# Query-key product by one plain fp32 matmul per head and slice, in place of two fp32r matmuls of split operands

## Chip, cores and metric

The kernel runs on one NeuronCore of one Trainium2 chip. The metric is the device time of one execution in microseconds (us). All inputs and outputs are fp32. The five engines of the core are called PE (TensorE), DVE (VectorE), ACT (ScalarE), POOL (GpSimd) and SP (SyncE, which issues most DMAs here).

## What is computed

A relational graph layer (625 nodes, 512 features, 10000 edges, 8 relations) is followed by an attention layer whose keys and values are condensed to L = 100 slots. The part that matters here is the attention, with G = 8 groups of H = 16 heads of 128 dimensions:

```
q = (xn @ Wq_w + Wq_b).reshape(b, s, G, H, DQK)
kc = jnp.einsum('bsd,bsl->bld', k, w).reshape(b, L, G, DQK)
vc = jnp.einsum('bsd,bsl->bld', v, w).reshape(b, L, G, DV)
qk = jnp.einsum('bsghd,blgd->bghsl', q, kc) * (1.0 / DQK ** 0.5)
att = jax.nn.softmax(qk, axis=-1)
z = jnp.einsum('bghsl,blgd->bsghd', att, vc).reshape(b, s, G * H * DV)
zn = _l2norm(z, G * H * DV) * wz_g1
h1 = jax.nn.silu(zn @ wz_w1 + wz_b1)
```

## The kernel before

**Stages.** Up to about 550 us the kernel runs the graph layer. From there to about 605 us it makes the condensed keys `kf` (128 dimensions x 8 groups x 100) and values. Then come 32 units of 4 heads each, and a tail with the second feed-forward matrix.

**Precision.** The large products are made of three fp32r matmuls (`three`, L1214 to L1217): an operand is split into a high part (ACT copies it to a float32r tile, `hi`, L631) and a low part (DVE subtracts the high part from the source, `lo`, L836; POOL does so for weights). `three` adds high x high, high x low and low x high. Small products, transposes among them, are plain fp32 matmuls.

**The query side.** The queries are never formed. A unit first computes P = Wq times kf for its four heads (`queries(v, kb)`), one slice kb of 128 of the 512 features at a time, four slices; the scores of 125 nodes are then `three` of xn and P (`scores(j)`, five blocks). For P the keys lie in `kc` as high and low part side by side (2 x 100 columns), and the unit's weights (1 MB, `wq_raw`) are split into `wq_h` (one ACT copy of 128x2048) and `wq_l` (four POOL subtractions of 128x512). For each head and slice, L1392 multiplies `wq_h` with both parts of the keys (200 columns) and L1393 adds `wq_l` times the high part (100 columns). The result has two parts per head, that are added by ACT and DVE: `second_p` (L716) copies the second part out of the accumulator, `sum_p` (L1048) adds the first; then `hi_p` and `lo_p` split the sum into `p_h` and `p_l`. One slice takes two banks of the accumulator, and outside unit 0 all four slices use the same two, so each slice waits until `sum_p` of the one before is done.

**Order.** Each engine's order is written out by hand in its `unit_step`. On PE a unit v does, in this order: the five `scores`, the five transposes of the probabilities (`turn`, L1447), the four `queries` of unit v+1, the four `values` (attention times values), and between all these the sixteen steps `h1` of the first feed-forward product of unit v-1 (12 matmuls of 314 columns each). Unit 0 has no `h1`, since no unit is before it. `values(1)` writes banks 4 and 5, which the slices of P also use, and waits for the last `sum_p`. On POOL a unit does five `normalise`, the subtractions of `wq_l` and of the feed-forward weights `w_l` (`split_w1`), and four additions into `zacc`. ACT's `hi_z` computes the squares that feed `zacc`; the square of head h waits for the addition of head h-1.

**Start of unit 0.** `lm_done` is given by DVE when keys, values and the bias rows `bq` are ready; ACT's first `second_p`, the bias rows' round trip through memory and the loads `brow` and `wq_raw` of unit 1 wait for it.

Of the kernel before, what the change touches and what calls it, by code (L numbers as in the profile page):

```python
# [61 lines left out]
def build_layer(nc, x, src, dst, etype, w_rel_t, b_rel, cols, wk_t, w_kv, aw1, aw1_b, aw2, aw2_b, b_v,  # L62
# [16 lines left out]
    class Shelf:  # L79
# [16 lines left out]
    wq_raw = whole.put("wq_raw", [128, HU, D])  # L96
    w1_raw = whole.put("w1_raw", [128, HU, FH])
    kc = whole.put("kc", [128, G, 2, L], F32R)
# [95 lines left out]
    kf = lm.put("kf", [128, G, L])  # L194
# [6 lines left out]
    wq_h = att.put("wq_h", [128, HU, D], F32R)  # L201
    wq_l = att.put("wq_l", [128, HU, D], F32R)
# [5 lines left out]
    at_l = att.put("at_l", [L, HU, SPAD], F32R)  # L208
    z_at = att.at
# [8 lines left out]
    p_second = att.put("p_second", [128, UC])  # L218
    p_sum = att.put("p_sum", [128, UC])
# [21 lines left out]
    assert SPAD <= 2 * UC  # L241
# [14 lines left out]
        "kc_mm", "kf_ready", "kc_hi", "kc_lo", "vc_mm", "vf_ready", "vc_hi", "vc_lo", "bq_mm", "bq_ready",  # L256
        "bq_saved", "lm_done", "wq_in", "wq_hi", "wq_lo", "w1_in", "w1_hi", "w1_lo", "brow_in", "p_mm", "p_second", "p_sum", "p_hi",
# [6 lines left out]
    wr_in = [sem(f"wr_in{k}") for k in range(2)]  # L264
    brel_in = [sem(f"brel_in{k}") for k in range(2)]
# [47 lines left out]
    def p_banks(v, kb, part):  # L313


        at = 2 * (kb % 2) if first(v) else 4
        return ps[:, at:at + 2, 0:4 * L].rearrange("p c (h a l) -> p c h a l", h=2, a=2)[:, :, :, part, :]

    def by_head(t):

        return t.rearrange("p (c h l) -> p c h l", c=2, h=2)
# [13 lines left out]
    def _(sp):  # L335
# [21 lines left out]
        sp.dma_start(wq_raw[:, :, :].rearrange("p h d -> p (h d)"), wq_t[0]).then_inc(S["wq_in"], 16)  # L357
# [65 lines left out]
        def load_wq(v):  # L423

            sp.wait_ge(S["wq_lo"], HU * v)
            sp.wait_ge(S["wq_hi"], v)
            sp.dma_start(wq_raw[:, :, :].rearrange("p h d -> p (h d)"),
                         wq_t[bass.ds(v, 1)].rearrange("a p n -> p (a n)")).then_inc(S["wq_in"], 16)
# [38 lines left out]
    def _(pool):  # L467
# [85 lines left out]
        def split_wq(v, heads):  # L553
            pool.wait_ge(S["wq_hi"], v + 1)
            for h in heads:
                pool.tensor_tensor(wq_l[:, h, :], wq_raw[:, h, :], wq_h[:, h, :].bitcast(F32),  # L556
                                   ALU.subtract).then_inc(S["wq_lo"], 1)
# [12 lines left out]
        def unit_step(v, k):  # L570
# [18 lines left out]
            more = not final(v, U - 1)  # L589
# [39 lines left out]
    def _(act):  # L629
# [48 lines left out]
        def split_wq(v):  # L678
            act.wait_ge(S["wq_in"], 16 * (v + 1))
            if not first(v):  # L680
                act.wait_ge(S["p_mm"], KB * v)
            hi(wq_h[:, :, :], wq_raw[:, :, :], "wq_hi")


# [6 lines left out]
        split_wq(0)  # L691
# [9 lines left out]
        act.wait_ge(S["kf_ready"], 1)  # L701
        hi(kc[:, :, 0, :], kf[:, :, :], "kc_hi")
# [15 lines left out]
        def hi_p(v, kb):  # L718
            act.wait_ge(S["p_sum"], KB * v + kb + 1)
# [3 lines left out]
            hi(p_h[:, kb, :], p_sum[:, :], "p_hi")  # L723
# [10 lines left out]
        def unit_step(v, k):  # L734
# [36 lines left out]
            if more:  # L771
                split_wq(v + 1)
# [53 lines left out]
    def _(dve):  # L826
# [203 lines left out]
        dve.wait_ge(S["kc_hi"], 1)  # L1030
        lo(kc[:, :, 1, :], kf[:, :, :], kc[:, :, 0, :], "kc_lo")
# [6 lines left out]
        for n in ("kc_lo", "vc_lo", "bq_ready"):  # L1038
# [3 lines left out]
        def sum_p(v, kb):  # L1042

            dve.wait_ge(S["p_second"], KB * v + kb + 1)
            if kb > 0 or not first(v):

                dve.wait_ge(S["p_lo"], KB * v + kb)
            dve.tensor_tensor(by_head(p_sum[:, :]), p_banks(v, kb, 0), by_head(p_second[:, :]), ALU.add)\  # L1048
                .then_inc(S["p_sum"], 1)
# [544 lines left out]
```

## Time and profile before

| | |
|---|---|
| time of three runs | 2221.45, 2225.12, 2225.37 us (median 2225.12) |
| profiled execution, span from first to last instruction | 2221.8 us |
| PE matmul busy | 2055.3 us (93%), 12346 instructions |
| PE weight loads | 1888.0 us (85%) |
| DVE / ACT / POOL busy | 1334.3 (60%) / 811.1 (37%) / 1272.3 us (57%) |
| DMA | 208.07 MB, mean 94 GB/s |
| mean granted clock of PE | 0.935 of full |

The device times of three further executions lie around the span of the profiled one, within 4 us. A matmul's record overlaps the next one's, since matmuls are pipelined: what counts is the distance from start to start, not the duration of one. PE's clock has two levels here, 1.2 and 2.4 GHz; a granted clock of 1.00 is 2.4 GHz.

### The profile page before, as it was taken

To read this page: it belongs to the slowest core of one execution; us is meant where nothing else is said; L and a number is where in the kernel's file an instruction comes from. 1 tells how busy PE (TensorE), PEld (TensorE's weight loads), DVE (VectorE), ACT (ScalarE), POOL (GpSimd) and SP (SyncE) were. 2 spreads that over 40 slices of the span, in tenths; PEclk is the share of its full clock that TensorE was granted. 3 is DMA by queue.
4 is the path that set the end of the run, shared out by engine and by line. 5 is a ranking of instruction groups with operands and counts; after the bars stand their busy time and mean duration, and the time that the engine had idled before them with its cause. 6 is when DMAs were issued, how large, how long until landed. Compare 5 with 4: busy or idle time off the path is not lost.

```text
span 2221.8 us, 35735 instructions
## 1 busy us (share of the span) xinstructions
PE 2055.3 (93%) x12346; PEld 1888.0 (85%) x12347; DVE 1334.3 (60%) x2430; ACT 811.1 (37%) x1167; POOL 1272.3 (57%) x1147
## 2 busy tenths in 40 slices
PE   6999926898779999999999999999999999999997
PEld 5777713343669999999999999999999999999995
DVE  5333305776456666666666666666666666666665
ACT  2111104453244344434334444434444434443443
POOL 3877777775056555555554555554555655555534
PEclk9999966565869999999999999999999999999999
DMA  6655517775011221211211211212121122121121
GB/s 207 174 167 166 159 42 250 205 206 163 22 65 62 79 83 61 79 60 60 79 69 74 72 67 60 75 64 83 60 79 60 61 78 81 62 79 61 43 82 45
DMA packets 57194, 208.07 MB, mean 94 GB/s; under 512 B 11361, under 2 KB 15745, under 8 KB 42051
## 3 DMA queue, kind: packets, MB, share of 16 engines
q1 hardware_dynamic: 39154, 165.00, 21.2%
q0 software_dynamic: 18000, 42.56, 7.5%
q8 instruction: 23, 0.38, 0.1%
q14 instruction: 17, 0.13, 0.0%
HBM read 183.94 MB, written 23.42 MB: 93 GB/s over the span
## 4 chain that ended last, share of the span: by engine, by line
PE 72%; POOL 10%; DMA 5%; issue 5%; DVE 5%; ACT 2%; SPq 0%; DVEq 0%; ACTq 0%; POOLq 0%
PE ps L1215 21%; PE ps L1217 20%; PE ps L1216 20%; POOL slots L527 9%; DMA msg<-h_table,srt 4%; PE ps L1392 3%; PE ps L1447 3%; PE ps L1393 1%; POOL msg L542 1%; DVE msg_l L836 1%; ACT msg_h L631 1%; DMA wr_raw<-in_w_rel_t 1%; DVE ht_l L836 0%; DVE w_l L1161 0%; PE ps L1349 0%
## 5 line engine op out<-in xcount | busy, mean ns | idle before, releaser
L1215 PE MATMUL ps<-z_h,w_h 128*128 128x314 f32 x2048 | 639.2, 312 | 3.8 <-DVE acc L1067 3.8
L1217 PE MATMUL ps<-z_h,w_l 128*128 128x314 f32 x2048 | 629.0, 307 | 0.0
L1216 PE MATMUL ps<-z_l,w_h 128*128 128x314 f32 x2048 | 627.9, 307 | 0.0
L550 POOL TENSOR_TENSOR w_l<-w_raw,w_h 128x512 fp32r<-128x512 f32 x256 | 335.7, 1337 | 214.3 <-ACT w_h L631 210.2
L1215 PEld LDWEIGHTS ps<-z_h,w_h 128*128 128x128 f32 x2048 | 386.1, 189 | 5.8 <-DVE acc L1067 4.0
L1216 PEld LDWEIGHTS ps<-z_l,w_h 128*128 128x128 f32 x2048 | 386.7, 189 | 0.2
L1217 PEld LDWEIGHTS ps<-z_h,w_l 128*128 128x128 f32 x2048 | 385.9, 188 | 0.0
L586 POOL TENSOR_TENSOR prob<-prob,srec 125x400 f32<-125x400 f32 x160 | 136.6, 853 | 334.6 <-DVE srec L1090 334.6
L610 POOL TENSOR_TENSOR zacc<-zacc,zsq 128x628 f32<-128x628 f32 x128 | 209.2, 1634 | 134.7 <-ACT zsq L762 134.7
L737 ACT ACTIVATE prob<-prob 125x400 f32<-125x400 f32 x160 | 86.1, 538 | 481.6 <-DVE prob L1086 481.6
L527 POOL DMA_INDIRECT slots<-pk,slot x160 | 208.3, 1302 | 86.8 <-issue 86.8
L1067 DVE TENSOR_TENSOR acc<-acc,ps 128x314 f32<-128x314 f32 x512 | 238.9, 477 | 30.9 <-PE ps L1217 30.7
L1215 PE MATMUL ps<-p_h,xn_h 128*125 128x400 f32 x640 | 230.5, 360 | 3.0 <-DVE p_l L836 3.0
L1216 PE MATMUL ps<-p_l,xn_h 128*125 128x400 f32 x640 | 222.2, 347 | 0.0
L1217 PE MATMUL ps<-p_h,xn_l 128*125 128x400 f32 x640 | 222.2, 347 | 0.0
L1101 DVE SCALAR_TENSOR_TENSOR z_l<-ps,g1u,z_h 128x628 fp32r<-128x628 f32 x128 | 111.7, 872 | 170.9 <-ACT zsq L762 170.9
L1286 PE MATMUL ps<-msg_h,hot 128*125 128x512 f32 x161 | 113.7, 706 | 81.9 <-DVE hot L929 77.8
L1286 PEld LDWEIGHTS ps<-msg_h,hot 128*125 128x125 f32 x161 | 42.6, 265 | 172.7 <-issue 172.2
L542 POOL DMA_INDIRECT msg<-h_table,srt x161 | 158.6, 985 | 53.3 <-issue 32.0
L758 ACT ACTIVATE z_h<-ps,g1u 128x628 fp32r<-128x628 f32 x128 | 100.6, 786 | 226.8 <-PE ps L1217 226.8
L556 POOL TENSOR_TENSOR wq_l<-wq_raw,wq_h 128x512 fp32r<-128x512 f32 x128 | 164.2, 1294 | 28.3 <-ACT wq_h L631 28.3
L1081 DVE TENSOR_TENSOR prob<-ps,brow 125x400 f32<-125x400 f32 x160 | 91.9, 575 | 115.4 <-PE ps L1217 115.4
(228 smaller groups left out, 4012.3 us busy)
## 6 DMA issues: line engine op xcount, KB each, us to landing
w_raw<-in_wz_w SPq DMA_DIRECT2D x64, 1024.0 KB, 4.8
wq_raw<-in_wq_t SPq DMA_DIRECT2D x32, 1024.0 KB, 4.9
h_table<-hout SPq DMA_DIRECT2D x80, 250.0 KB
wr_raw<-in_w_rel_t SPq DMA_DIRECT2D x17, 1024.0 KB, 13.3
brow<-bqk_rows SPq DMA_DIRECT2D x32, 195.3 KB
brel<-in_b_rel SPq DMA_DIRECT2D x17, 250.0 KB
wkv<-in_w_kv SPq DMA_DIRECT2D x4, 1024.0 KB
msg<-h_table,srt POOLq DMA_INDIRECT x161, 3.7
```

The source lines that it names most:

```text
L527: pool.indirect_dma_start(slots, bass.IndirectOffsetOnAxis(ap=slot[:, t:t + 1], axis=0), pk[:, t, :], None)\
L542: pool.indirect_dma_start(msg[:, k, :], None, h_table, bass.IndirectOffsetOnAxis(ap=srt[:, t, 0:1].bitcast(I32), axis=0))\
L550: pool.tensor_tensor(w1_l[f][:, h, :], w1_raw[:, h, :], w1_h[f][:, h, :].bitcast(F32), ALU.subtract).then_inc(S["w1_lo"], 1)
L556: pool.tensor_tensor(wq_l[:, h, :], wq_raw[:, h, :], wq_h[:, h, :].bitcast(F32), ALU.subtract).then_inc(S["wq_lo"], 1)
L586: pool.tensor_tensor(pj, pj, spread(srec[:, j % SR, :], [RB, HU, L]), ALU.mult)\
L610: pool.tensor_tensor(zacc[:, :], zacc[:, :], zsq[:, :], ALU.add).then_inc(S["z_acc"], 1)
L1067: dve.tensor_tensor(a, a, ps[:, 2 + n % 2, 0:SC], ALU.add).then_inc(S["h_acc"], 1)
L1101: dve.scalar_tensor_tensor(out=z_l[k][:, h, :].rearrange("p (c n) -> p c n", c=2), in0=z_banks(h), scalar=g1u[:, h:h + 1], in1=z_h[k][:, h ...
L1215: pe.matmul(dst, lh, rh, start=start, stop=False)
L1216: pe.matmul(dst, lh, rl, start=False, stop=False)
L1217: return pe.matmul(dst, ll, rh, start=False, stop=stop)
L1286: pe.matmul(dst, hot[:, k, 0:RB], msg_h[:, k, :], start=False, stop=False)
```

## The change

The four heads' weights and the keys are no longer split. `queries` makes one plain fp32 matmul per head and slice, `wq_raw` times `kf`, 100 columns, into one bank per slice (400 columns for four heads). `wq_h`, `wq_l`, `kc`, `p_second` and `p_sum` go, with the ACT copy and POOL subtractions that filled the first two, and the ACT copy and DVE addition that put P together; `hi_p` and `lo_p` read P from its bank. `wq_raw` becomes two buffers, so a load waits for the matmuls of the unit before and for no split. Unit 0 uses banks 0 to 3; later units use banks 4 and 5 in turn. `values(1)` now waits for the last `p_l`. Some tiles of the tail change places.

```diff
-    kc = whole.put("kc", [128, G, 2, L], F32R)
+    kf = whole.put("kf", [128, G, L])
...
-    wq_h = att.put("wq_h", [128, HU, D], F32R)
-    wq_l = att.put("wq_l", [128, HU, D], F32R)
+    wq_raw = (wq_raw0, att.put("wq_raw1", [128, HU, D]))
...
+    def p_bank(v, kb):
+
+        at = kb if first(v) else 4 + kb % 2
+        return ps[:, at, 0:UC]
...
+        def load_wq(v, k):
+
+            if not (isinstance(v, int) and v == 1):
+                sp.wait_ge(S["p_mm"], KB * (v - 1))
...
-        split_wq(0, range(HU))
...
             normalise(1)
             if not first(v):
                 split_w1(v - 1, 1, range(3, 4))
-            if more:
-                split_wq(v + 1, range(0, 1))
             normalise(2)
-            if more:
-                split_wq(v + 1, range(1, 3))
             normalise(3)
-            if more:
-                split_wq(v + 1, range(3, 4))
             normalise(4)
...
-        def second_p(v, kb):
-
+        def hi_p(v, kb):
             act.wait_ge(S["p_mm"], KB * v + kb + 1)
-            nc.scalar.activation(by_head(p_second[:, :]), p_banks(v, kb, 1), ACT.Copy).then_inc(S["p_second"], 1)
...
-            hi(p_h[:, kb, :], p_sum[:, :], "p_hi")
+            hi(p_h[:, kb, :], p_bank(v, kb), "p_hi")
...
-            lo(p_l[:, kb, :], p_sum[:, :], p_h[:, kb, :], "p_lo")
+            lo(p_l[:, kb, :], p_bank(v, kb), p_h[:, kb, :], "p_lo")
...
-                pe.wait_ge(S["wq_lo"], HU * (v + 1))
-            if kb >= 2 or not first(v):
-
-                pe.wait_ge(S["p_sum"], KB * v + kb - (1 if first(v) else 0))
+                pe.wait_ge(wq_in[k], 16 * (v // 2 + 1))
+            if not first(v):
+
+                pe.wait_ge(S["p_lo"], KB * v + kb - 1)
...
-                both = kc[:, bass.ds(g, 1), :, :].rearrange("p g a l -> p (g a l)")
-                pe.matmul(dst, wq_h[:, h, cut], both, start=True, stop=False)
-                mm = pe.matmul(dst[:, 0:L], wq_l[:, h, cut],
-                               kc[:, bass.ds(g, 1), 0, :].rearrange("p g l -> p (g l)"), start=False, stop=True)
+                mm = pe.matmul(dst[:, h * L:(h + 1) * L], wq_raw[k][:, h, cut],
+                               kf[:, bass.ds(g, 1), :].rearrange("p g l -> p (g l)"), start=True, stop=True)
             mm.then_inc(S["p_mm"], 1)
...
-                    pe.wait_ge(S["p_sum"], KB * (v + 2))
+                    pe.wait_ge(S["p_lo"], KB * (v + 2))
```

PE at the start of unit 0, where the bias rows' product (`kf`, `colc`) ends and P of unit 0 begins, before the change:

```order
L1374 MATMUL ps<-kf,colc 16x100 [waits kf_ready]
L1392 MATMUL ps<-kc,wq_h 128x200 [waits wq_lo,vf_ready,kc_lo]
L1393 MATMUL ps<-kc,wq_l 128x100
...
L1392 MATMUL ps<-kc,wq_h 128x200 [waits p_sum]
...
L1215 MATMUL ps<-p_h,xn_h 125x400 [waits p_lo,lm_done]
```

The same place in the changed kernel; one row of the order is one matmul of the program.

```order
L1311 MATMUL ps<-kf,colc 16x100 [waits kf_ready]
L1311 MATMUL ps<-kf,colc 16x100 x7
L1326 MATMUL ps<-kf,wq_raw_53 128x100 [waits wq_in0,vf_ready]
L1326 MATMUL ps<-kf,wq_raw_53 128x100 x15
L1152 MATMUL ps<-p_h,xn_h 125x400 [waits p_lo,lm_done]
```

The 32 fp32r matmuls with two waits inside became 16 plain ones with none, and the wait for the keys' low part is gone.

ACT in unit 0 from the fourth block's transposed probabilities to the first head's z, before the change (`w_h` are the feed-forward weights, `zsq` the squares of z):

```order
L716 ACTIVATE p_second<-ps 128x400 [waits p_mm]
L631 ACTIVATE at_h<-ps 100x4x125 [waits prob_t]
L631 ACTIVATE p_h<-p_sum 128x400 [waits p_sum]
L631 ACTIVATE w_h_142<-w_raw 128x2048 [waits w1_in]
L716 ACTIVATE p_second<-ps 128x400 [waits p_mm]
L758 ACTIVATE z_h_137<-ps,g1u 128x628 [waits unit_cols,z_mm]
L762 ACTIVATE zsq<-ps 128x628 [waits z_acc]
L631 ACTIVATE p_h<-p_sum 128x400 [waits p_sum]
```

The same place after it:

```order
L609 ACTIVATE p_h<-ps 128x400 [waits p_mm]
L609 ACTIVATE at_h<-ps 100x4x125 [waits prob_t]
L609 ACTIVATE p_h<-ps 128x400 [waits p_mm]
L609 ACTIVATE w_h_140<-w_raw 128x2048 [waits w1_in]
L720 ACTIVATE z_h_135<-ps,g1u 128x628 [waits unit_cols,z_mm]
L724 ACTIVATE zsq<-ps 128x628 [waits z_acc]
L609 ACTIVATE p_h<-ps 128x400 [waits p_mm]
```

Each slice has one ACT copy instead of two, and that copy waits for PE's matmuls and no longer for DVE's addition. The third slice's copy stands ahead of the copy of `w_h`.

## Rows read from the trace of the kernel before

**Rows 1.** Windows: busy us (count) of PE, weight loads, DVE, ACT, POOL; granted clock; DMA.

```profile
610.50:620.50 10.00, 6.79 (x26) 6.43 (x26) 4.03 (x7) 3.04 (x7) 5.54 (x7) 0.50 0.42 125
634.50:661.50 27.00, 21.25 (x83) 19.11 (x82) 14.10 (x23) 13.62 (x22) 15.54 (x12) 0.56 0.24 85
662.00:2110.00 1448.00, 1448.00 (x9897) 1445.32 (x9897) 949.80 (x1753) 597.69 (x874) 808.32 (x727) 1.00 0.19 69
```

**Rows 2.** Single lines: count, ns min/median/max, first and last start in us.

```profile
L1362 PE MATMUL ps<-ct,wkv x64: 275/275/333, 590.1 to 597.2; 128*128 128x100 f32 x64
...
L1368 PE MATMUL ps<-wkv,ct x16: 592/592/595, 597.3 to 603.7; 128*100 128x512 f32 x16
```

**Rows 3.** Timeline of PE in the loop (start, us, line), around one slice of P.

```profile
1499.94 0.26 PE L1392 MATMUL ps<-kc,wq_h 128*128 x1
...
1500.77 0.37 PE L1215 MATMUL ps<-z_h,w_h 128*128 128x314 f32 x1
1500.98 0.31 PE L1216 MATMUL ps<-z_l,w_h 128*128 128x314 f32 x1
1501.13 0.31 PE L1217 MATMUL ps<-z_h,w_l 128*128 128x314 f32 x1
```

**Rows 4.** Timeline of PE in the loop, around one turn.

```profile
717.37 0.59 PE L1447 MATMUL ps<-ident,prob 125*100 125x125 f32 x4
...
717.98 0.35 PE L1216 MATMUL ps<-p_l,xn_h 128*125 128x400 f32 x1
718.17 0.34 PE L1217 MATMUL ps<-p_h,xn_l 128*125 128x400 f32 x1
```

**Rows 5.** Groups by line and shape: count, busy us, mean ns, idle before.

```profile
L556 POOL TENSOR_TENSOR wq_l<-wq_raw,wq_h 128x512 fp32r<-128x512 f32 x128 | 164.2, 1294 | 28.3 <-ACT wq_h L631 28.3
...
L1048 DVE TENSOR_TENSOR p_sum<-ps,p_second 128x400 f32<-128x400 f32 x128 | 73.4, 573 | 53.9 <-ACT p_second L716 47.2
L631 ACT ACTIVATE p_h<-p_sum 128x400 fp32r<-128x400 f32 x128 | 68.3, 534 | 3.9 <-DVE p_sum L1048 3.9
...
L716 ACT ACTIVATE p_second<-ps 128x400 f32<-128x400 f32 x128 | 64.0, 500 | 10.0 <-PE ps L1393 7.3 <-DVEq L1040 2.3
L631 ACT ACTIVATE wq_h<-wq_raw 128x2048 fp32r<-128x2048 f32 x32 | 60.9, 1903 | 0.0
```

**Rows 6.** Timeline of PE at the start of unit 0 (last column: idle before, releaser).

```profile
606.60 0.36 PE L1392 MATMUL ps<-kc,wq_h 128*128 128x200 f32 x1 [0.80 <-DVE kc L836]
...
610.24 0.36 PE L1392 MATMUL ps<-kc,wq_h 128*128 128x200 f32 x1 [1.65 <-DVE p_sum L1048]
...
617.08 0.67 PE L1215 MATMUL ps<-p_h,xn_h 128*125 128x400 f32 x1 [3.04 <-DVE p_l L836]
```

**Rows 7.** Timeline of ACT at the start of unit 0.

```profile
609.07 0.50 ACT L716 ACTIVATE p_second<-ps 128x400 f32<-128x400 f32 x1 [2.33 <-DVEq L1040]
```

**Rows 8.** Timeline of DVE at the start of unit 0.

```profile
621.33 0.57 DVE L1081 TENSOR_TENSOR prob<-ps,brow 125x400 f32<-125x400 f32 x1 [4.39 <-PE ps L1217]
```

**Rows 9.** DMA issues of the page: count, KB each, median us to landing.

```profile
wq_raw<-in_wq_t SPq DMA_DIRECT2D x32, 1024.0 KB, 4.9
...
brow<-bqk_rows SPq DMA_DIRECT2D x32, 195.3 KB
```

**Rows 10.** Timeline of SP's DMA issues at the start of unit 0.

```profile
610.82 0.28 SPq L431 DMA_DIRECT2D brow<-bqk_rows  x1
```

**Rows 11.** Timeline of PE, later in unit 0.

```profile
638.50 0.36 PE L1392 MATMUL ps<-kc,wq_h 128*128 128x200 f32 x1 [1.12 <-POOL wq_l L556]
...
641.55 0.54 PE L1392 MATMUL ps<-kc,wq_h 128*128 128x200 f32 x1 [1.50 <-DVE p_sum L1048]
...
652.18 0.63 PE L1215 MATMUL ps<-at_h,vcu_h 100*128 100x314 f32 x1 [1.98 <-DVE p_sum L1048]
```

**Rows 12.** Timeline of POOL, later in unit 0.

```profile
647.28 5.29 POOL L550 TENSOR_TENSOR w_l<-w_raw,w_h 128x512 fp32r<-128x512 f32 x4 [5.33 <-ACT w_h L631]
652.53 1.52 POOL L610 TENSOR_TENSOR zacc<-zacc,zsq 128x628 f32<-128x628 f32 x1
```

More of the change, by code:

```diff
@@ L95, in build_layer @@
     colc = whole.put("colc", [128, C_END])
-    wq_raw = whole.put("wq_raw", [128, HU, D])
+    wq_raw0 = whole.put("wq_raw0", [128, HU, D])
     w1_raw = whole.put("w1_raw", [128, HU, FH])
-    kc = whole.put("kc", [128, G, 2, L], F32R)
+    kf = whole.put("kf", [128, G, L])
     vc_h = whole.put("vc_h", [L, G, DK], F32R)
@@ L217, in build_layer @@
     brow = att.put("brow", [RB, UC])
-    p_second = att.put("p_second", [128, UC])
-    p_sum = att.put("p_sum", [128, UC])
+    znorm_rest = att.put("znorm_rest", [128, SPAD - UC])
     vcu_h = att.put("vcu_h", [L, DK], F32R)
@@ L228, in build_layer @@
     assert att.at <= nc.sbuf_usable_end, (att.at, nc.sbuf_usable_end)
-    assert p_at - whole.at >= 4 * FB * D and z_at - p_at >= 2 * 4 * FB * D
+    assert z_at - whole.at >= 3 * 4 * FB * D
     w2_raw = Shelf(whole.at).put("w2_raw", [128, FB, D])
     o = Shelf(whole.at).put("o", [RB, NB, D])
-    fin = Shelf(p_at)
+    fin = Shelf(whole.at + 4 * FB * D)
     w2_h = fin.put("w2_h", [128, FB, D], F32R)
@@ L255, in build_layer @@
         "wt2_max", "wt2_exp", "wt2_ready", "wt_t", "w_sh", "w_exp", "w_ready", "lm_mm", "lm_ev", "ct_ready",
-        "kc_mm", "kf_ready", "kc_hi", "kc_lo", "vc_mm", "vf_ready", "vc_hi", "vc_lo", "bq_mm", "bq_ready",
-        "bq_saved", "lm_done", "wq_in", "wq_hi", "wq_lo", "w1_in", "w1_hi", "w1_lo", "brow_in", "p_mm", "p_second", "p_sum", "p_hi",
+        "kc_mm", "kf_ready", "vc_mm", "vf_ready", "vc_hi", "vc_lo", "bq_mm", "bq_ready",
+        "bq_saved", "lm_done", "w1_in", "w1_hi", "w1_lo", "brow_in", "p_mm", "p_hi",
         "p_lo", "score_mm", "biased", "max_ready", "shifted", "exp_ready", "sum_ready", "rec_ready", "prob_ready",
@@ L264, in build_layer @@
     wr_in = [sem(f"wr_in{k}") for k in range(2)]
+    wq_in = [sem(f"wq_in{k}") for k in range(2)]
     brel_in = [sem(f"brel_in{k}") for k in range(2)]
@@ L311, in build_layer @@
     OB = (4, 5, 6, 7, 0)
[L313 to L321, printed above, removed]
+    def p_bank(v, kb):
+        at = kb if first(v) else 4 + kb % 2
+        return ps[:, at, 0:UC]
     def z_banks(h):
@@ L356, in _ @@
         sp.dma_start(bvb[:, :], b_v.to_broadcast([L, G * DK])).then_inc(S["kv_in"], 16)
-        sp.dma_start(wq_raw[:, :, :].rearrange("p h d -> p (h d)"), wq_t[0]).then_inc(S["wq_in"], 16)
+        sp.dma_start(wq_raw0[:, :, :].rearrange("p h d -> p (h d)"), wq_t[0]).then_inc(wq_in[0], 16)
         sp.dma_start(w1_raw[:, :, :].rearrange("p h d -> p (h d)"), wz_w1[0, 0]).then_inc(S["w1_in"], 16)
@@ L421, in load_w1 @@
                          wz_w1[bass.ds(v, 1), f].rearrange("a p n -> p (a n)")).then_inc(S["w1_in"], 16)
[L423 to L428, printed above, removed]
+        def load_wq(v, k):
+            if not (isinstance(v, int) and v == 1):
+                sp.wait_ge(S["p_mm"], KB * (v - 1))
+            sp.dma_start(wq_raw[k][:, :, :].rearrange("p h d -> p (h d)"),
+                         wq_t[bass.ds(v, 1)].rearrange("a p n -> p (a n)")).then_inc(wq_in[k], 16)
         def load_brow(v):
@@ L551, in split_w1 @@
                                    ALU.subtract).then_inc(S["w1_lo"], 1)
[L553 to L557, printed above, removed]
-        split_wq(0, range(HU))
         pool.wait_ge(S["lm_done"], 1)
@@ L587, in normalise @@
                     .then_inc(S["prob_ready"], 1)
-            more = not final(v, U - 1)
             normalise(0)
@@ L676, in _ @@
         over_messages(act, split_msg, PAUSE + 3, hi_a1)
[L678 to L682, printed above, removed]
         act.wait_ge(S["ln_var"], 2)
@@ L778, in unit_step @@
             if more:
-                second_p(v + 1, 0)
+                hi_p(v + 1, 0)
             hi_att(3)
             if more:
-                hi_p(v + 1, 0)
-                second_p(v + 1, 1)
+                hi_p(v + 1, 1)
             hi_att(4)
             if more:
-                hi_p(v + 1, 1)
+                hi_p(v + 1, 2)
             split_w1(v, 0)
-            if more:
-                second_p(v + 1, 2)
             hi_z(0)
             if more:
-                hi_p(v + 1, 2)
-                second_p(v + 1, 3)
+                hi_p(v + 1, 3)
             hi_z(1)
-            if more:
-                hi_p(v + 1, 3)
             hi_z(2)
@@ L1036, in _ @@
                         ps[0:HG, 4:6, 0:4 * L].rearrange("p c (g l) -> p c g l", g=4)).then_inc(S["bq_ready"], 1)
-        for n in ("kc_lo", "vc_lo", "bq_ready"):
+        for n in ("kf_ready", "vc_lo", "bq_ready"):
             dve.wait_ge(S[n], 1)
         dve.nop().then_inc(S["lm_done"], 1)
[L1042 to L1049, printed above, removed]
         def lo_p(v, kb):
             dve.wait_ge(S["p_hi"], KB * v + kb + 1)
-            lo(p_l[:, kb, :], p_sum[:, :], p_h[:, kb, :], "p_lo")
+            lo(p_l[:, kb, :], p_bank(v, kb), p_h[:, kb, :], "p_lo")
         for kb in range(KB):
-            sum_p(0, kb)
             lo_p(0, kb)
@@ L1146, in unit_step @@
             lo_z(1)
-            if more:
-                lo_p(v + 1, 3)
             add(13)
```

39 lines of the change are left out of this document (12 added, 27 removed).

## The prediction

> **What bounds the kernel now.** I read the page first (busy shares and the slices), then the windows, then PE's timeline in the loop and in unit 0. From 662 to 2110 us PE has a record in flight for 1448.00 of 1448.00 us, at granted clock 1.00, while DVE is busy 950 us, ACT 598 and POOL 808 [rows 1]. So for 31 of the 32 units nothing but the distance between PE's own instructions counts, and work taken from ACT, DVE and POOL there is worth nothing. Unit 0 is the other case. It has no feed-forward steps to put between its waits, PE is busy 6.79 of 10 us and 21.25 of 27 us in the two windows of it, and the granted clock is 0.50 and 0.56 [rows 1], that is mostly the level of 1.2 GHz. There a removed wait can be worth its length.
>
> **PE's cost in the loop.** Per unit the change removes 32 fp32r matmuls and puts 16 plain fp32 ones in their place. How long does one take? Rows 2 hold the very shape: 128 weights x 128, 100 columns, fp32, at full clock. The program writes 32 of them (8 groups x 4 slices) and the trace has 64 records, so one plain fp32 matmul is two records, each with its own weight load. 63 distances fill 7.1 us (590.1 to 597.2): 112.7 ns per record, 225.4 per matmul. The pair that goes: from the first L1392 at 1499.94 to the second feed-forward matmul at 1500.98 lie 1.04 us, holding the eight matmuls of a slice and one feed-forward matmul. The latter's normal distance is 0.15 (1500.98 to 1501.13), so eight cost 0.89 us, 111 to 112 ns each [rows 3]. A pair streams 300 columns, 125 ns at 2.4 GHz, and takes 223, so something else sets its pace: the two weight loads, which are the same before and after. Eight records stand in a slice before and eight after. With 112.0 against 112.7 ns the loop pays 0.7 ns x 32 records x 31 units = +0.7 us. Bounds of the per-record cost from the same rows: reading errors of 0.05 us in either span give 1 ns, so -0.5 to +2 us for the loop.
>
> What column count would say is worse. L1368, 512 columns at full clock, has records 6.4/15 = 427 ns apart, 0.83 ns a column [rows 2]; two records make 1.67 ns a column, which at 2.4 GHz is four cycles. A head and slice goes from 300 column steps to 400. It would cost if columns set the pace; at 100 columns a record streams for 83 ns, under the 112.7 that it takes, so about 30 ns are in hand.
>
> The Trainium skill ("FP8 and Floating Point Precision", section "TensorE Precision Notes") has the same fact as a rule against this change: true FP32 takes four passes through the array. The trace agrees (427 ns twice for 512 columns). By the rule alone a head would cost 100 columns more, 42 ns at 2.4 GHz, and 512 such heads and slices 21 us, a time near 2240; by the row of the same shape it costs 1.4 ns.
>
> **Work removed from the others.** POOL loses 128 subtractions (164.2 us), ACT 32 copies of 1.9 us and 128 of 0.5 (125 us), DVE 128 additions (73.4 us) [rows 5]. In the loop all of it lies beside PE's unbroken work: 0 us. The moved waits do no harm there. The third and fourth slice wait for `p_l` of the slice two back, which has several steps of 1.7 us (12 x 0.145) between. `values(1)` waits for the last `p_l` where it waited for the last sum: after `values(0)` DVE now has z_l and one subtraction to do, before it had z_l, a subtraction and an addition. It also stands two steps, 3.5 us, behind the last slice. If that cover failed, `values(1)` and all of PE behind it would wait for ACT's copy and DVE's subtraction, 0.53 + 0.57 us per unit at the most, 34 us in all; nothing in the rows points to it. The `wq_raw` loads (1 MB, 4.9 us [rows 9]) are issued earlier in the unit on SP's queue, ahead of `brow`'s and a feed-forward load that wait for later events anyway.
>
> **Start of unit 0.** P started at 606.60 after 0.80 us for the keys' low part; now it starts at 605.8. Its 32 records at 112.7 ns end at 609.4, without the stall of 1.65 us [rows 6], since each slice has its own bank. ACT could not copy before 609.07, when DVE's `lm_done` let it go [rows 7], and what sets `lm_done` (the values' low part and the bias copy) stays. From there the four slices were a chain of four links through ACT and DVE, and the scores started at 617.08 [rows 6]. Now the four ACT copies (0.53 each [rows 5]) run ahead and DVE subtracts behind them at 0.57 each (the length of its other pass over 128x400, [rows 5]): 609.07 + 0.54 + 4 x 0.57 and small gaps = 612.0. Gain 5.1 us. What is late next is DVE's bias add at 621.33 [rows 8], which would move to about 616.3 and needs `brow`, issued at 610.82 [rows 10]. The trace doesn't show when it landed, only that it was there by 621.33. At the pace of the weight loads (1024 KB in 4.9 us) its 195 KB are there by 616 [rows 9]. So this term lies between 0 and -5.1; I take -5.1, nearest to the load row.
>
> **Later in unit 0.** PE waited 1.12 us for `wq_l`, 1.50 and 1.98 for sums, 4.6 us [rows 11]. The first two are gone, and with them the turn behind, ACT's copy of `w_h` and POOL's four subtractions of `w_l` come 2.6 us earlier. But that POOL block (647.28 to 652.57) is followed by the first `zacc` (652.53, 1.52 us [rows 12]), and the second head's square, needed for z_l and so for `values(3)`, waits for that. The other 2.0 us of PE's waits end there, at a POOL block which moves by 2.6. I take -2.6; bounds 0 (all of it ends at another wait) and -4.6.
>
> **Clock.** Unit 0 is at 1.2 GHz for much of its length. If fewer waits kept the clock at 2.4 GHz, up to about half of the 6.79 us and 0.44 of the 21.25 us of PE's work [rows 1] could go, 12 us; a good part would end in waits for DVE and POOL. I take 0, with the gain as a rival: the two kernels have the same idle stretches ahead of the scores (now 609.4 to 612.0).
>
> **Sum.** +0.7 - 5.1 - 2.6 = -7.0 us on a span of 2221.8, 2214.8. The median of the runs shown is 2225.12, 3.3 above that span; against it the change makes **2218.1**. The tail has no term: its tiles change places and no wait there changes its meaning.
>
> **Rivals.**
> - *Unit 0 gives it back.* `brow` is late, or POOL's block and the square's wait take all. Then 0 to -3 us remain: 2222 to 2225. For: the landing isn't shown, and POOL and DVE are the next in every chain of unit 0. Against: the sizes of the DMAs.
> - *The clock stays up in unit 0.* Half of the 12 us on top: 2212. For: PE has fewer gaps. Against: the gap at 609 to 612 stays.
> - *A change of mode drains the array* (slower). In rows 2 plain fp32 follows plain fp32; in the loop it stands between fp32r matmuls, on both sides of four slices a unit. If at each of these 31 x 4 x 2 = 248 borders one weight load isn't hidden, 112 ns each, it is +27.8 us: 2218.1 + 27.8 = 2246. It decides against the change from 7.0 / 248 = 28 ns per border. Against it stand the turns, four plain transposes between fp32r matmuls: from 717.37 to 717.98 are 0.61 us, less the next score matmul's 0.19 it is 0.42, 105 ns per transpose [rows 4], no more than a weight load each, borders included.
> - *Columns set the pace* within the loop, by the four passes: 42 ns x 496 heads and slices there = +20.8, so 2239. The Trainium skill's page named above states the passes. Against it is the row of the same shape.
>
> **How the numbers follow.** Forecast (unit 0 gains 5 to 9 us, the loop pays nearly nothing) 0.50; unit 0 gives it back 0.22; clock stays up 0.16; drained borders or column pace 0.12. The measurement of this kernel tells about 0.2%, 4.5 us, from no change. The forecast gives mostly faster, the second rival no change, the third faster, the last two slower; a part of the forecast (gains under 4.5 us) is no change too. So faster 0.60, no change 0.29, slower 0.11. The range goes from the clock's case with a margin, 2209, to the case of no gain, 2226; the slower rivals are left out.
>
> **What would show it right or wrong.** After the change PE's records per slice should be 8, 112 to 113 ns apart, with PE's count of instructions unchanged; borders should be as tight as before. The first scores should start near 612, DVE's first bias add near 616, unit 1 should begin 7 to 8 us earlier, and the loop from there to the last unit should be as long as before within 2 us. POOL, DVE and ACT should each lose the busy time named. Wrong would be: an idle entry of PE on `p_l` in the loop, a distance over 115 ns in a slice, a bias add that waits for the DMA, or a gap ahead of `values(3)` that has grown to what the others lost.

## The result and the profile after

| | before | after |
|---|---|---|
| times, five runs each | 2220.34 to 2225.37, median 2221.45 us | 2209.08 to 2214.34, median 2213.34 us |
| after / before | | 0.9949 [0.9933, 0.9966] |
| the same kernel once more, in another session (before at 2223.90) | | 2216.21 us, 0.9971 [0.9955, 0.9986] |
| span of the profiled execution | 2221.8 us | 2212.6 us |

The change is faster by 0.5%, in the repeat by 0.3%: 11.3 and 6.4 us by the ratios, which are not the quotients of the medians; the medians themselves lie 8.1 and 7.7 us apart. The forecast of 2218.1 us stands for 7.0 us, 0.3%. The profiled executions differ by 9.2 us, but not all of it belongs to the change. The first product of the keys, which the change leaves alone, starts at different times:

```profile
587.58 7.37 PE L1299 MATMUL ps<-ct,wkv 128*128 128x100 f32 x64
...
L1152 PE MATMUL ps<-p_h,xn_h x640: 337/344/676, 609.3 to 2112.6; 128*125 128x400 f32 x160
```

That is after: PE's timeline, and a single line (count, ns min/median/max, first and last start in us). Before has the same two as follows:

```profile
590.09 7.37 PE L1362 MATMUL ps<-ct,wkv 128*128 128x100 f32 x64
...
L1215 PE MATMUL ps<-p_h,xn_h x640: 337/346/665, 617.1 to 2121.4; 128*125 128x400 f32 x160
```

Over all fourteen profiled executions of this study that product starts anywhere from 583.2 to 592.6 us, so the graph layer scatters by more than the change is worth. Some of the removed work does stand ahead of that product: ACT's first copy of `wq_h`, and POOL's subtractions behind it. Is it the difference? ACT's timeline, three lines of before and then one of after:

```profile
557.34 0.21 ACT L686 ACTIVATE vn<-vn 125x10 f32<-125x10 f32 x1 [11.71 <-DVE vn L960]
...
566.75 1.89 ACT L631 ACTIVATE wq_h<-wq_raw 128x2048 fp32r<-128x2048 f32 x1
...
570.75 0.78 ACT L694 ACTIVATE hid<-ps,c 100x628 f32<-100x628 f32 x1 [0.81 <-PE ps L1217]
```

```profile
554.55 0.21 ACT L657 ACTIVATE vn<-vn 125x10 f32<-125x10 f32 x1 [11.71 <-DVE vn L914]
```

It is not. The two executions are 2.79 us apart already at `vn`, ahead of the copy. Behind the copy ACT still stood idle 0.81 us for PE, so the copy held nothing up, and only P waits for POOL's part. From here on times are counted from the start of the keys' first product (T0). The table holds single profiled executions: first score of unit 0, DVE's first bias add, first score of unit 1, and the last start of the scores' row.

| us after T0 | first score | bias add | unit 1 | last score | loop (unit 1 to last) |
|---|---|---|---|---|---|
| before | 26.99 | 31.24 | 68.13 | 1531.3 | 1463.2 |
| after | 21.68 | 26.67 | 61.07 | 1525.0 | 1464.0 |
| after, repeat | 21.68 | 26.60 | 62.59 | 1525.5 | 1462.9 |

The change brings 6.3 us by the last score, 5.8 in the repeat. Of the 9.2 us of the profiled pair 2.5 are the scatter ahead of T0 and 0.4 lie behind the last score (100.4 us from there to the end of the span before, 100.0 after, 100.7 in the repeat). What the ratio 0.9949 has over 0.9971 is not explained by any trace; their intervals overlap. The end repeats within 0.5 us, the border between unit 0 and the loop only within 1.5.

**Work removed.** The page of after, lines of its first part:

```profile
PE 2045.7 (92%) x12346; PEld 1879.9 (85%) x12347; DVE 1231.6 (56%) x2301; ACT 704.5 (32%) x1006; POOL 1100.3 (50%) x1019
```

PE has the same count of records. POOL lost 172, DVE 103, ACT 107 us of busy time, and the kernel 6. DVE lost more than the 73 us of its additions: the subtractions for `p_l` shrank too, from a mean of 785 to 571 ns; why, no run shows. ACT lost less than the 125 us that the prediction named.

**The loop.** Windows of after (columns as in [rows 1]), then PE's timeline around one slice of P:

```profile
610.00:620.00 10.00, 5.37 (x28) 5.02 (x27) 4.29 (x9) 1.32 (x3) 4.78 (x6) 0.93 0.55 213
...
640.00:650.00 10.00, 6.80 (x24) 6.19 (x24) 3.10 (x4) 4.23 (x7) 8.26 (x7) 0.50 0.30 105
652.00:2100.00 1448.00, 1448.00 (x9891) 1444.86 (x9890) 854.12 (x1630) 498.95 (x723) 645.30 (x607) 1.00 0.18 69
```

```profile
1490.89 1.03 PE L1326 MATMUL ps<-kf,wq_raw 128*128 x8
1491.70 0.39 PE L1152 MATMUL ps<-z_h,w_h 128*128 128x314 f32 x1
1491.93 0.31 PE L1153 MATMUL ps<-z_l,w_h 128*128 128x314 f32 x1
1492.08 0.31 PE L1154 MATMUL ps<-z_h,w_l 128*128 128x314 f32 x1
```

PE still has a record in flight for 1448.00 of 1448.00 us. From the slice's first record to the second feed-forward matmul lie 1.04 us (1490.89 to 1491.93), as in [rows 3]. The plain fp32 slice costs what the split pair did.

**Unit 0.** PE's timeline of after, against [rows 6, 11]:

```profile
603.22 3.81 PE L1326 MATMUL ps<-kf,wq_raw 128*128 128x100 f32 x32
609.26 0.42 PE L1152 MATMUL ps<-p_h,xn_h 128*125 128x400 f32 x1 [2.22 <-DVE p_l L790]
...
618.50 1.05 PE L1379 MATMUL ps<-ident,prob 125*100 125x125 f32 x4 [4.63 <-POOL prob L571]
...
634.60 0.61 PE L1379 MATMUL ps<-ident,prob 125*100 125x125 f32 x4 [2.34 <-DVE at_l L790]
...
641.41 0.63 PE L1152 MATMUL ps<-at_h,vcu_h 100*128 100x314 f32 x1 [1.20 <-DVE p_l L790]
...
646.91 0.63 PE L1152 MATMUL ps<-at_h,vcu_h 100*128 100x314 f32 x1 [2.00 <-DVE z_l L1043]
```

DVE and SP of after, against [rows 8, 10]:

```profile
614.25 0.57 DVE L1023 TENSOR_TENSOR prob<-ps,brow 125x400 f32<-125x400 f32 x1 [5.14 <-DMA brow<-bqk_rows]
```

```profile
608.30 0.28 SPq L425 DMA_DIRECT2D brow<-bqk_rows  x1
608.62 0.82 SPq L421 DMA_DIRECT2D wq_raw<-in_wq_t  x2
```

All 32 records of P run in one piece, 3.81 us, and one gap of 2.22 us follows where before had four links through ACT and DVE. The granted clock of the next ten us is 0.93, where [rows 1] had 0.50. The repeat has the same gap, 2.22 us, and 0.69: its clock was at 0.59 from 610 to 612 us, where after has 1.00, so this part differs from execution to execution. The bias add now waits for `brow`, where before it waited for PE [rows 8]. It goes at 614.25, 5.95 us after the DMA's issue, and in the repeat, at the lower clock, just as early. PE then waits 4.63 us for the probabilities (3.00 in the repeat), and by 640 to 650 its clock is at 0.50, the level of 1.2 GHz, in both.

The change itself put more behind `brow`. With two buffers SP issues two weight loads, 2 MB, one right after the other. Before, SP's timeline has 27.63 us from the start of the first issue to the end of the second, so only 1 MB stood right behind `brow`:

```profile
611.19 27.63 SPq L427 DMA_DIRECT2D wq_raw<-in_wq_t  x2
```

The waits later in the unit moved rather than went. Before, PE waited 1.12 us for `wq_l`, 1.50 and 1.98 for sums [rows 11], and ahead of `values(3)` it waited

```profile
656.48 0.63 PE L1215 MATMUL ps<-at_h,vcu_h 100*128 100x314 f32 x1 [0.80 <-DVE z_l L1101]
```

After, the lines above show 2.34 us for `at_l`, 1.20 for `p_l` and 2.00 for `z_l`; the repeat has 2.34, 1.70 and 1.99. From the first turn to unit 1 PE is idle for 7.81 us before, 7.36 after and 7.13 in the repeat.

### The profile page after: what moved, and what is told of

It reads as the page before. It is cut to its first block, busy times and chain, and to the rows that moved or that the text cites. A ratio compares the mean times of both kernels' runs of the same rounds, so it can differ in the third digit from the quotient of the medians.

```text
span 2212.6 us, 35072 instructions
## 1 busy us (share of the span) xinstructions
PE 2045.7 (92%) x12346; PEld 1879.9 (85%) x12347; DVE 1231.6 (56%) x2301; ACT 704.5 (32%) x1006; POOL 1100.3 (50%) x1019
## 4 chain that ended last, share of the span: by engine, by line
PE 71%; POOL 11%; DMA 6%; issue 5%; DVE 5%; ACT 1%; SPq 0%; DVEq 0%; ACTq 0%; POOLq 0%
PE ps L1152 21%; PE ps L1154 20%; PE ps L1153 20%; POOL slots L521 9%; DMA msg<-h_table,srt 5%; PE ps L1326 5%; PE ps L1379 3%; POOL msg L536 1%; DVE msg_l L790 1%; ACT msg_h L609 1%; DMA wr_raw<-in_w_rel_t 1%; DVE ht_l L790 0%; DVE w_l L1098 0%; PE ps L1286 0%; PE ps L1299 0%
## 5 line engine op out<-in xcount | busy, mean ns | idle before, releaser
L588 POOL TENSOR_TENSOR zacc<-zacc,zsq 128x628 f32<-128x628 f32 x128 | 197.2, 1541 | 134.8 <-ACT zsq L724 134.8
L609 ACT ACTIVATE at_h<-ps 100x500 fp32r<-100x500 f32 x160 | 94.0, 587 | 191.7 <-PE ps L1379 191.7
```

What stands on the lines that cost most here:

```text
L588: pool.tensor_tensor(zacc[:, :], zacc[:, :], zsq[:, :], ALU.add).then_inc(S["z_acc"], 1)
L609: nc.scalar.activation(dst, source, ACT.Copy).then_inc(S[done], 1)
```

## The experiments

All of them change the kernel after, but for one, which is said to change the kernel before. Ratios are to before, in the same session.

**The removed work, put back.** ACT copies 128x2048 and POOL subtracts four times 128x512, at the places where the weights were split; nobody reads the result (an addition to the computation).

```diff
+            dead(range(0, 1))        # POOL, after normalise(1); 1-2 after (2), 3 after (3)
...
+                hi(dead_h[:, :, :], xn_h[:, :, 0:D].bitcast(F32), "dead_hi")   # ACT
```

> The changed kernel, with one ACT copy of 128x2048 and four POOL subtractions of 128x512 put back into each of units 0 to 30, at the places where the weights' split stood. They read xn_h and write a tile that nothing else reads, so they add work and no wait of PE. Theory (all the gain is in unit 0, the loop is bounded by PE alone): from unit 1's first score to the last unit's scores as long as in the changed kernel within 1 us (about 1464 us); in unit 0 the copy and the subtractions delay an exponential or a normalise by 0 to 1.5 us. Time 0 to 2 us above the changed kernel, 2213 to 2216. Rival (the removed work of 164 us on POOL and 61 us on ACT was worth something in the loop): 5 us or more above it.

Groups by shape of this kernel:

```profile
L580 POOL TENSOR_TENSOR dead_h<-xn_h,dead_h 128x512 fp32r<-128x512 f32 x124 | 159.3, 1296 | 0.6 <-ACT dead_h L624 0.6
L624 ACT ACTIVATE dead_h<-xn_h 128x2048 fp32r<-128x2048 f32 x31 | 59.0, 1905 | 0.0
```

Measured: 2215.92 us, 0.9960 [0.9942, 0.9978]; last score T0 + 1525.9, 0.4 to 0.9 us behind the two executions of after, loop 1463.0. So 218 us of POOL and ACT work are worth under 1 us, as expected.

**The chain of unit 0, put back.** Each slice waits for the `p_l` of the one before, with everything else as after.

```diff
             if not first(v):
                 pe.wait_ge(S["p_lo"], KB * v + kb - 1)
+            elif kb > 0:
+                pe.wait_ge(S["p_lo"], kb)
```

> The changed kernel, but in unit 0 each slice of P waits for the low part of the slice before, as a chain of PE, ACT and DVE. Theory: the chain of about 2.2 us a slice starts when ACT is let go at lm_done (2.7 us ahead of the first score in the changed kernel), so the first scores start 4 to 5 us later than in the changed kernel; but there the bias add waited for the brow DMA until 2.8 us after the scores of the first block were done, so only 2 to 4 us reach the bias add and unit 1 (the upper end if the scores then run at 1.2 GHz). Time +2 to +4 us, 2215 to 2217. Rival (the brow wait is not what held the bias add): all 4 to 5 us and more arrive in unit 1.

PE's timeline:

```profile
600.43 1.14 PE L1328 MATMUL ps<-kf,wq_raw 128*128 128x100 f32 x8
604.94 1.88 PE L1328 MATMUL ps<-kf,wq_raw 128*128 128x100 f32 x8 [3.37 <-DVE p_l L790]
608.02 2.03 PE L1328 MATMUL ps<-kf,wq_raw 128*128 128x100 f32 x8 [1.20 <-DVE p_l L790]
611.25 2.03 PE L1328 MATMUL ps<-kf,wq_raw 128*128 128x100 f32 x8 [1.20 <-DVE p_l L790]
614.58 0.67 PE L1152 MATMUL ps<-p_h,xn_h 128*125 128x400 f32 x1 [1.29 <-DVE p_l L790]
```

and DVE's:

```profile
619.05 0.57 DVE L1023 TENSOR_TENSOR prob<-ps,brow 125x400 f32<-125x400 f32 x1 [4.62 <-PE ps L1154]
```

Measured: 2220.87 us, 0.9997 [0.9977, 1.0016]; first score 29.79, bias add 34.26, last 1531.0. The end is 5.5 to 6.0 us behind after's, back at before's 1531.3, so a chain in this place is worth as much as the whole gain. But this is not before's chain: it is 2.8 us longer (first score at 26.99 before), and the bias add comes 3.0 us later than before's, yet the end doesn't. From the bias add to the last score are 1496.7 us here and 1500.1 before. So the rest of the change is worth 3.3 us in unit 0 when the bias add waits for PE and not for `brow`; after itself, with 1498.3 and 1498.9, shows 1.2 to 1.8 of them. The expected size, 2 to 4 us, was missed. I had counted a link with the eight records at about 1 us; after the first gap of 3.37 us they take 2.03, at the lower clock, so a link is 3.23 us. The chain costs its waits and its clock.

**Bias copied first.** DVE copies the bias rows before it splits the values, so `brow`'s round trip starts earlier; and the same in the kernel before, as its own experiment.

```diff
-        dve.wait_ge(S["vc_hi"], 1)
-        lo(vc_l[:, :, :], vf[:, :, :], vc_h[:, :, :], "vc_lo")
...                                    # copy of bq
+        dve.wait_ge(S["vc_hi"], 1)
+        lo(vc_l[:, :, :], vf[:, :, :], vc_h[:, :, :], "vc_lo")
```

> The changed kernel, with DVE's copy of the bias rows (bq) moved ahead of the values' low part. The copy can start about 1 us and end about 2 us earlier, so the store of bq goes out 2 us earlier, lm_done comes 0.9 us earlier and the brow DMA is issued about 1.9 us earlier. Theory (brow's landing, 5.9 us after its issue, is what starts unit 0's softmax in the changed kernel): the first bias add comes 1.9 us earlier, and unit 1 too; time about -1.9 us, 2211.5. Rival (ACT's and DVE's chain of P is what starts it): 0.9 us at the most.

> The same edit in the kernel before the change. Theory (there the bias add waited for PE's scores, at the end of a chain that lm_done starts, and brow had long landed): the first bias add and unit 1 come 0.9 us earlier, as lm_done does, not 1.9; time 0.9 us below the kernel before. Rival (brow held the bias add there too): 1.9 us earlier.

DVE's timeline, first of the changed kernel with this edit, then of before with it:

```profile
613.31 0.57 DVE L1023 TENSOR_TENSOR prob<-ps,brow 125x400 f32<-125x400 f32 x1 [4.61 <-DMA brow<-bqk_rows]
```

```profile
621.86 0.57 DVE L1081 TENSOR_TENSOR prob<-ps,brow 125x400 f32<-125x400 f32 x1 [4.62 <-PE ps L1217]
```

Measured: on after 2213.01 us, 0.9949 [0.9921, 0.9977], `brow` issued 2.06 us earlier, bias add 25.22 (1.4 earlier, 1.9 expected), last score 1522.8 (2.2 to 2.7 earlier, more than the bias add explains). The time alone can't be told from after's 0.9949 and 0.9971. On before 2222.56 us, 0.9993 [0.9977, 1.0008], `brow` issued 1.45 us earlier, bias add 31.03 (0.2 earlier, 0.9 expected), last score 1531.4: nothing. The load binds after the change and did not before, as what released the bias add in each says too.

**Wider fp32 matmuls.** The same P matmuls with 128 and with 160 columns (the extra columns are not used).

```diff
-                mm = pe.matmul(dst[:, h * L:(h + 1) * L], wq_raw[k][:, h, cut],
-                               kf[:, bass.ds(g, 1), :].rearrange("p g l -> p (g l)"), start=True, stop=True)
+                mm = pe.matmul(dst[:, h * L:h * L + 128], wq_raw[k][:, h, cut],
+                               kfx[:, bass.ds(g * L, 128)], start=True, stop=True)      # and 160
```

> The changed kernel, with every fp32 matmul of P 128 columns wide instead of 100: the 28 extra columns are the neighbouring group's keys (or a pad of zeros) and land where the next head's matmul overwrites them, or beyond the fourth head. Theory (each of the two records of a matmul is paced by its weight load, about 112 ns, and streams beside it): 128 columns stream for 0.83 x 128 = 107 ns, still under it, so the loop from unit 1's first score to the last scores stays at 1464 us within 1 us and the time at that of the changed kernel. Rival (columns set the pace, 0.83 ns each): 23 ns x 992 records = +23 us.

> The same with 160 columns. Theory: the records now stream for 133 ns, more than the weight load of 112, so each costs 21 ns more: 992 x 21 ns = +20.6 us in the loop, 1484 to 1485 us, time about 2234. Rival (columns from the start): 60 x 0.83 x 992 = +50 us. A third possibility, that plain fp32 hides its stream entirely: 0.

One slice of PE's timeline, with 128 columns and with 160:

```profile
1489.27 1.06 PE L1331 MATMUL ps<-kfx,wq_raw 128*128 x8
...
1490.31 0.31 PE L1155 MATMUL ps<-z_l,w_h 128*128 128x314 f32 x1
```

```profile
1502.86 1.25 PE L1331 MATMUL ps<-kfx,wq_raw 128*128 x8
1503.84 0.41 PE L1154 MATMUL ps<-z_h,w_h 128*128 128x314 f32 x1
1504.09 0.31 PE L1155 MATMUL ps<-z_l,w_h 128*128 128x314 f32 x1
```

Measured: 128 columns 2213.54 us, 0.9951 [0.9930, 0.9972], the slice 1.04 us, loop 1464.0, as with 100. 160 columns 2236.27 us, 1.0048 [1.0026, 1.0070], the slice 1.23 us, loop 1486.2, 22 to 23 us more. So up to 128 columns something other than columns sets the pace, and at 160 columns do: (1.23 - 0.15) / 4 = 270 ns for a head and slice. The Trainium skill ("FP8 and Floating Point Precision", section "TensorE Precision Notes") says four passes for true FP32. An estimate by it is 4 x 160 cycles at 2.4 GHz, 267 ns, and the trace agrees there; at 100 columns the same estimate is 167 ns, and the trace has 222.

That the other thing is the weight load, a row of after shows. The bias rows' product streams the same 100 columns in plain fp32 at granted clock 1.00, but its weights are 16 columns wide and not 128 (a single line, then PE's timeline):

```profile
L1311 PE MATMUL ps<-kf,colc x16: 249/249/260, 601.7 to 603.0; 128*16 128x100 f32 x16
...
601.75 1.55 PE L1311 MATMUL ps<-kf,colc 128*16 128x100 f32 x16
```

Fifteen distances fill 1.55 - 0.25 = 1.30 us, 87 ns each, near the 83 ns that 100 columns take at 0.83, where records with the wide weights are 111 to 113 ns apart.

**Gaps filled.** Unused fp32r matmuls of 400 columns (work added to the computation) stand in PE's gaps of unit 0: 20 before the first turn, 6 and 10 before the third and fifth, 4 and 8 before the second and fourth `values`. Once alone, and once together with the bias copied first.

```diff
+            def fill(n):
+                if first(v):
+                    for _ in range(n):
+                        pe.matmul(ps[0:RB, 2, 0:UC], xn_h[:, 0, 0:RB], xn_l[:, 0, 0:UC], start=True, stop=True)
```

> The changed kernel, with 48 extra fp32r matmuls of 400 columns (results not used) in unit 0 alone, put before the waits of PE whose gaps they fit into: 20 before the first turn (gap 4.6 us), 6 before the third, 10 before the fifth, 4 before the second and 8 before the fourth values. Theory (the 1.2 GHz level in unit 0 follows from PE's gaps, and PE's work there is only partly on the path): the granted clock of the 30 us after the first turn rises from about 0.7 to near 1; PE's work saves up to 6 us, of which DVE's and POOL's chains leave 1 to 3 us: unit 1 starts 1 to 3 us earlier, time 2211. Rival 1 (the clock costs nothing there, all gaps end at DVE or POOL): 0. Rival 2 (the extra matmuls run past their gaps): 1 to 3 us later.

> The extra matmuls of unit 0 and the earlier bias copy together, as a candidate for the best version. Theory: the two add up, -1.2 us (what the earlier copy gave unit 1's start in its own run) and -1 to -3: unit 1's first score 57 to 59 us after the keys' product begins, against 61.1 in the changed kernel; time about 2210.

Windows of the filled kernel:

```profile
610.00:620.00 10.00, 8.23 (x49) 7.55 (x48) 7.21 (x15) 2.23 (x5) 1.70 (x2) 1.00 0.25 105
630.00:640.00 10.00, 6.85 (x44) 6.00 (x43) 2.61 (x4) 5.55 (x8) 6.49 (x5) 1.00 0.07 15
640.00:650.00 10.00, 8.77 (x43) 8.54 (x44) 5.45 (x9) 5.16 (x7) 5.78 (x7) 0.83 0.23 92
```

Measured: filled alone 2212.27 us, 0.9936 [0.9919, 0.9952], last score 1522.7; both 2210.17 us, 0.9919 [0.9895, 0.9944], last 1520.1. PE does more and the unit is shorter: from the first bias add to the fifth DVE takes 14.4 us where after has 16.0 and 16.7. For the granted clock the windows have to start equally far from T0 (583.17 us in this execution). From 30, 40 and 50 us after it, ten us each, it is 1.00, 1.00 and 0.89 here, 0.83, 0.90 and 0.50 after, and 0.66, 0.85 and 0.50 in the repeat. The two edits add up: 2.3 to 2.8, 2.2 to 2.7, together 4.9 to 5.4 us. With both, unit 1 starts at 56.46, a little below the expected 57 to 59.

**The load alone.** Does `brow` take 6 us by itself, or because the two weight loads (2 MB) stand right behind it? Here SP issues them only when it has landed, with both edits above.

```diff
+        sp.wait_ge(S["brow_in"], 16)      # ahead of the load of wq_raw for unit 1
```

> e8_both, with the two 1 MB loads of wq_raw held back until the first brow has landed. Theory A (brow's 6 us from issue to landing are the share it gets beside those 2 MB): it lands 2 to 3 us after its issue, the bias add waits for PE's scores instead (done about 1 us after they were), and unit 1 starts 1 to 2 us earlier relative to the keys' product, 55 us. Theory B (the 6 us are brow's own, a broadcast of 125 rows of 1.6 KB): nothing moves, 56.5 us. The held loads have 15 us until the first slice of unit 1's P needs them.

SP's and DVE's timelines:

```profile
605.54 0.28 SPq L425 DMA_DIRECT2D brow<-bqk_rows  x1
608.70 0.83 SPq L421 DMA_DIRECT2D wq_raw<-in_wq_t  x2
```

```profile
610.20 0.57 DVE L1024 TENSOR_TENSOR prob<-ps,brow 125x400 f32<-125x400 f32 x1 [2.72 <-PE ps L1155]
```

Measured: 2208.70 us, 0.9937 [0.9916, 0.9958]. The weight loads, which wait for `brow`, are issued 3.16 us after it, so it landed within that (within 3.28 us in the next experiment), against 5.9 to 6.6 us in the executions whose bias add waited for it with the loads right behind. The bias add waits for PE again, at 23.33, yet unit 1 starts at 56.34 where 55 was expected, and the last score is at 1520.0, no better than with both edits (1520.1). PE's and POOL's timelines give the reason:

```profile
612.08 3.77 PE L1413 MATMUL ps<-xn_l,xn_h 128*125 128x400 f32 x20
615.69 0.59 PE L1380 MATMUL ps<-ident,prob 125*100 125x125 f32 x4
```

```profile
613.55 0.85 POOL L572 TENSOR_TENSOR prob<-prob,srec 125x400 f32<-125x400 f32 x1 [2.38 <-DVE srec L1033]
```

The probabilities are ready at 614.40 (613.55 + 0.85), and PE's first turn follows at 615.69, when the 20 unused matmuls are done. So the filling seems to take back what the load gave; the next experiment tries that.

**Twelve fills in place of twenty**, otherwise as the last. Its expectation stands third below; the first two belong to after and to the pair of edits, measured once more in the session of the load alone.

```diff
-            fill(20)
+            fill(12)
```

> The changed kernel itself, unaltered, on the same chip as the next one and against the same runs of the kernel before. Ratio to the kernel before between 0.994 and 0.998 (forecast 0.9968, measured 0.9949).

> The kernel of e8_both again, to compare with the changed kernel on one chip: unit 1 started 4.6 us earlier relative to the keys' product in its profile, so about 4.5 us, 0.2%, below e10_changed_again.

> e9_brow_alone with 12 instead of 20 extra matmuls before the first turn. In e9 the probabilities of the first block were ready at 614.40, 2.3 us after PE's scores ended, but the 20 extra matmuls held PE until 615.69. Theory (brow's early landing gave nothing in e9 only because the filling was sized for the old gap): 12 of them (2.2 us) end with the wait, the first turn comes 1.3 us earlier, the scores' last start 1518.7 us after the keys' product begins, against 1520.0 in e9. Rival (something else holds unit 0 at that length, the clock or POOL's block): 1520.

PE's timeline with twelve:

```profile
615.10 2.32 PE L1413 MATMUL ps<-xn_l,xn_h 128*125 128x400 f32 x12
617.48 0.64 PE L1380 MATMUL ps<-ident,prob 125*100 125x125 f32 x4
```

Measured: after again 2216.21 us, 0.9971 [0.9955, 0.9986], last 1525.5; both edits again 2209.00 us, 0.9927 [0.9912, 0.9943], last 1520.4; twelve fills 2208.72 us, 0.9927 [0.9910, 0.9944], last 1518.8. By the traces the last is the shortest, 6.2 to 6.7 us ahead of after (1525.0 and 1525.5); by its time it can't be told from the pair of edits. The last score 1518.8 is what the theory said (1518.7), so the twenty had taken back 1.2 us. The pair and after ran in one session: 2209.00 against 2216.21 us, 7.2 us where 4.5 was expected and the traces have 5.1; their intervals don't meet. So the pair beats both kernels by its times, the version with twelve by its trace and, against the repeat, by its interval.

## Why the prediction was right, step by step

- **What bounds.** Right: of 7.0 us forecast, 5.8 to 6.3 came by the traces (8.1 and 7.7 by the medians), and all of it in unit 0. A chain put back at its start takes 5.5 to 6.0 us, but it is longer than before's was, so how the gain divides between the chain and the rest of unit 0 is known only for after as it stands: 4.6 us are there at the bias add, 1.2 to 1.8 come later.
- **The loop, +0.7.** A slice is 1.04 us in both. The loop's length differs by +0.8 in one pair and -0.3 in the other, so the 0.7 isn't resolved and is not contradicted. The bounds on it were too narrow: 0.05 us on the slice's eight records is 6 ns each and not 1 (only 63 distances make it 1). That the two differences lie within them owes nothing to this working. Column pace is ruled out at 100 columns (128 cost nothing more) and is there at 160; that the two weight loads set it is borne out by the row with narrow weights. The drained borders are ruled out: 248 of them at 28 ns would be 7 us, and the slice with both borders, for which that would be 0.06, still takes 1.04 us.
- **Work removed, 0 in the loop.** Right; the first experiment puts under 1 us on the weights' part (218 of the 382 us of busy time that went). The removed additions of ACT and DVE were not put back alone.
- **Start of unit 0, -5.1.** The scores start 5.3 us earlier. P's start moved by 0.87 (0.8 forecast), the rest is the chain. The bias add moved by 4.6 only. Here the step "At the pace of the weight loads (1024 KB in 4.9 us) its 195 KB are there by 616" was too generous: it took a load's median as if nothing else ran, and did not see that with two buffers 2 MB start right behind where 1 MB did before. `brow` needed 5.95 us, at most 3.2 alone. In the kernel with the load alone the add follows the first score by 2.58 us; by that it would go at 24.3 after, so `brow` costs 2.4 us. I had not counted these, since at the lower clock PE's own scores would have ended later: the two misses nearly cancel, which is luck.
- **Later in unit 0, -2.6.** Too large, and its mechanism did not carry. From the bias add to unit 1 are 36.89 us before, 34.40 and 35.99 after: -2.5 and -0.9. By the last score, which repeats better, it is -1.8 and -1.2, the loop included, for which -2.6 and +0.7 stood. The waits on `wq_l` and on sums went, 4.6 us, but about as much came back: 2.34 us at `at_l`, which had no such wait before, 1.20 at `p_l`, and 2.00 at `z_l` where before had 0.80. That is one of the prediction's own signs of being wrong, the grown gap ahead of `values(3)`. PE's idle time from the first turn to unit 1 fell by only 0.5 to 0.7 us; what the rest of the 1.2 to 1.8 us is stays open.
- **Clock, 0.** The sum is near, the reason given failed. That "the two kernels have the same idle stretches ahead of the scores" does not hold: one gap of 2.22 us stands where four links did, and the next ten us have 0.93 and, in the repeat, 0.69, where before had 0.50. It gained nothing at the bias add, which waited for `brow` in both and comes 26.67 and 26.60 us after T0. In after the clock then fell behind the 4.63 us gap (1.00 from 616 to 618 us, 0.64 from 618 to 620), in the repeat earlier. The rival of the clock was half right: the filled kernel collects another 2.3 to 2.8 us.
- **Unit 0 gives it back.** Wrong in size. But both its grounds, `brow` and POOL and DVE as the next in every chain, did take a part: 2.4 us at the bias add, and the waits that came back later in the unit. Of the signs of being wrong two showed, the bias add that waits for the DMA and that grown gap; the others, in the loop, did not.

Not settled: which part of the 2.3 to 2.8 us of the filled kernel is PE at the higher clock and which are effects on the order of the others. One trace bears on it. With the chain put back, no matmul is added, the granted clock is 1.00 and 0.96 in the twenty us from 620, and DVE's first to fifth bias add take 14.4 us too, as in the filled kernel. The kernel before was not filled.

## What to carry to other kernels

When several small matmuls of split operands become one fp32 matmul, count weight loads as well as columns: the one with the larger time set the price here, and both forms had the same number of weight loads. Look for the gain where PE waits, here in the pipeline's first unit, since work taken from engines beside an unbroken PE was worth under 1 us. When a chain there gets shorter, ask at once which transfer was hidden behind it, and what is issued right behind that transfer. Do not book a removed wait as its length: ask which wait stands next. And when an experiment puts a chain back, compare its length with the one that was removed before you call it the cause.

## What the runs showed of the hardware

- A plain fp32 matmul with 128 x 128 weights is two records with their own weight loads, 111 to 113 ns apart at 100 and at 128 columns; at 160 columns a record takes 135 ns (270 / 2). With weights of 128 x 16 and 100 columns the records are 87 ns apart.
- Plain fp32 between fp32r matmuls shows no cost at the borders: a slice takes 1.04 us in both forms.
- A 195 KB load took 5.9 to 6.6 us from issue to the instruction that it let go with 2 MB issued 0.3 us behind it, and at most 3.16 and 3.28 us with them held back.
- Unused matmuls in PE's gaps shortened the path by 2.3 to 2.8 us in the traces, with the granted clock at 0.89 in the ten us from T0 + 50 where it was 0.50. The times alone, 0.9936 [0.9919, 0.9952] against 0.9949 [0.9933, 0.9966] and 0.9971 [0.9955, 0.9986], lean the same way but overlap.
